# A gated attention and expert kernel: x loaded features first, and normalised there with mean and deviation spread along the free axis

## The chip, the cores and the metric

One core of one Trainium2 chip runs the whole program. The metric is the device time of one execution in microseconds, as the median of several runs. Engines are called PE (matmul; PEld is its weight load), DVE (VectorE), ACT (ScalarE), POOL (GpSimd) and SP (SyncE, which here only issues DMAs).

## The reference, cut to what matters

32 batches of 256 tokens with 512 features; 16 heads of 32; 32 experts.

```python
xn = (x - mean(x)) / sqrt(var(x) + 1e-5)
q, k, v = xn @ Wq + bq, ctx @ Wk + bk, ctx @ Wv + bv
attn = softmax(q_h @ k_h.T / sqrt(32))                # per head
x = x + tanh(g_xattn) * ((attn @ v_h) @ Wo + bo)
xn2 = (x - mean(x)) / sqrt(var(x) + 1e-5)
probs = softmax(xn2 @ gate_w.T + gate_b, axis=tokens) # 8 top tokens per expert
merged = sum over an expert's tokens of val * xn2
x = x + tanh(g_ffn) * scatter(val * (gelu(merged @ w1) @ w2))
```

## The kernel before, in words

Two stages follow each other. In the first (`attention_and_routing`, to about 1400 us) every engine runs `step(b, g, k)` for b = -1 to 33, where g is b // 4 and k is b % 4. A step has 16 head steps s. At head step s, PE makes the scores of head s of batch b (L768, into `S`), the four transposes of the exponentials of head s - 2 (L778, into `TP`), at s = 2, 6, 10, 14 the products with v (L790, into `O`), and then a quarter of one projection: at s = 0 to 3 the queries of batch b + 1 (`project_T` with `w_q`, `xT`), at 4 to 7 the output of batch b - 1 (`w_o`, `oT`), at 8 to 11 the keys of b + 1 (`w_k`, `cT`), at 12 to 15 its values (`w_v`, `cT`). DVE takes the maxima (L599), ACT the exponentials (L395), which PE needs two head steps later. What each engine does beside that stands in `step` by head step and is executed in the written order. There is no scheduler: the order is the code's, and engines wait for each other by semaphores (`after`).

Projections are made in two halves: each operand is kept as a rounded high half (index 0) and the rest, the low half (index 1), and three of the four products are added.

For x of batch b + 2 the step b does this: DVE's statistics at s = 0, 1 (`norm_sums`, L514), ACT's first guess of the inverse deviation at s = 2 (`norm_guess`), DVE's correction at s = 4 (`norm_step`, L524 to L530) and the normalising line at s = 7 (`norm_apply`, L535, x - mean times inverse deviation, tokens on the partitions). PE turns x (`turn_tiles`, L721, 2 x 4 transposes of `xt` into the PSUM bank `M`) at s = 10 and 12, and DVE takes both halves of `xT` from `M` (`both_halves`, L550, L552) at the same head steps. The context comes from the host with features first (`ct`); DVE splits it at s = 2 and 6 (`split_ctx`, L542, L544).

The second layer norm (LN2, tile `ln2`, data `x2`) works on batch b - 1: residual at s = 6 and 8 (L571), statistics at 7 and 9, step at 11, line at 12; PE turns x2 at s = 13 and 14, also through `M`. POOL loads x again into `x2` (L322), adds a bias to it (L340) and stores the sums (L343). The spread denominators `rden` are DVE's at s = 8 and 0 (`invert`); PE turns them at s = 9 and 1 (`spread`), ACT copies them to `o_n` (`scale`), after which `rden` is free until the next `invert`. At k = 1 a routing part for four batches uses `lg`, `picked`, `pickedT` and, as `merged`, again `rden`.

SP issues, in this order per step: fills of `q_stack` j = 0, 1, the load of ct, fills j = 2, the load of xt, twelve fills of `k_stack`, then q and k fills of j = 3. Each fill is one DMA of 128 KB.

The second stage (`experts_and_combine`) streams the expert weights through the `ring`, which lies over tiles of the first stage.

Of the kernel before, what the change touches and what calls it, by code (L numbers as in the profile page):

```python
# [13 lines left out]
F32 = mybir.dt.float32  # L14
F32R = mybir.dt.float32r
ACT = mybir.ActivationFunctionType
AX = mybir.AxisListType
# [111 lines left out]
def attention_and_routing(nc, st, sh, w1, w2, x, ctx, wq, wk, wv, wo, bo, consts, x2_dram, merged_dram, picked_dram):  # L129
# [16 lines left out]
    xt = sh.over("xt", merged_at, [P, TT, D])  # L146
    xT = sh.over("xT", merged_at + TT * D, [P, 2, KC, T], F32R)
    ct = sh.over("ct", biases_at, [P, KC, T])
    cT = sh.over("cT", biases_at + TT * D, [P, 2, KC, T], F32R)
# [15 lines left out]
    x2T_last = sh.over("x2T_last", merged_at + (NG - 2) * KC * P, [P, KC, T])  # L165
    x2T = [x2T_own[:, qq, :, :] for qq in range(GB - 1)] + [x2T_last]
    lg = sb("lg", [P, T])
    picked = sb("picked", [P, T])
    pickedT = sb("pickedT", [P, TT, P])
    merged = rden[:].rearrange("p q h d -> p (q h d)")  # L170
    mergedT = sh.m_raw[:, NG - 1, :, :, :].rearrange("p k a e -> p k (a e)")
# [22 lines left out]
    x_in = sem("x_in")  # L194
    load_w = [sem(f"load_{n}") for n in ("wq", "wk", "wv", "wo")]
# [47 lines left out]
    def _(sp):  # L243
# [14 lines left out]
        def step(b, g, k):  # L258
            prep = has(b, -1, B - 1)
            if prep:  # L260
                after(sp, q_lo, 2 * (b + 2))
                for j in range(2):
                    after(sp, score, H * b + 4 * j + 4)
                    fill_stack(j, q_stack, 0, (0, 1, 0, 1), q_in[j])
# [3 lines left out]
            if has(b, -2, B - 2):  # L268
                after(sp, cT_lo, 2 * (b + 2))
                sp.dma_start(ct[:], ctx[b + 2]).then_inc(c_in, 16)  # L270
# [3 lines left out]
            if has(b, -2, B - 3):  # L274
                after(sp, xT_mm, 2 * (b + 3))
                load(xt, x[b + 3], x_in)
# [15 lines left out]
        sp.dma_start(raw[2], wv).then_inc(load_w[2], 16)  # L292
        sp.dma_start(bo_row, bo.rearrange("(a n) -> a n", a=1)).then_inc(bo_in, 16)
        sp.dma_start(raw[3], wo).then_inc(load_w[3], 16)
        sp.wait_ge(xT_mm, 2)
        load(xt, x[1], x_in)
# [80 lines left out]
    def _(act):  # L377
# [40 lines left out]

        def take_v(b, i, par):
            after(act, v_mm, 2 * b + i + 1)  # L420
            after(act, pv, 4 * (b - 1))
            copy(v[:, par, i, :], A[i][:, :]).then_inc(v_out, 1)
# [11 lines left out]
        def step(b, g, k):  # L434
            attn, prep, fin, ahead = has(b, 0, B), has(b, -1, B - 1), has(b, 1, B + 1), has(b, -2, B - 2)
            routing = has(b, GB + 1, B + 2) and k == 1
            for s in range(H):
# [7 lines left out]
                if s == 2 and routing:  # L445
                    after(act, r_t, g)
                    copy(pickedT[:].rearrange("p a t -> p (a t)"), M[:, 0:TT * P]).then_inc(r_tout, 1)
# [3 lines left out]
                if s == 5 and routing:  # L451
                    after(act, r_mt, g)
                    after(act, m_out, 16 * (g - 1))
                    copy(mergedT[:].rearrange("p a t -> p (a t)"), M[:, :]).then_inc(r_mtout, 1)
                if s == 9 and attn:
                    scale(b, 0)
                if s in (13, 14) and fin:
# [7 lines left out]
                if s == 15 and fin and k == 0:  # L465
                    after(act, lg_mm, g)
                    after(act, r_dve, N_RDVE * (g - 1))
                    nc.scalar.activation(lg[:], M[:, 0:T], ACT.Identity, bias=gb).then_inc(lg_out, 1)
# [21 lines left out]
                if s == 0 and routing:  # L490
                    after(act, r_max, g)
                    nc.scalar.activation(lg[:], lg[:], ACT.Exp, bias=rt[:, 0:1], accum_out=rt[:, 1:2]).then_inc(r_exp, 1)
# [19 lines left out]
    def _(dve):  # L512
        def norm_sums(n, t, src, tile, s_sum, s_mom):
            nc.vector.bn_stats(tile[:, 6 * t:6 * t + 6], src[:, t, :]).then_inc(s_sum, 1)  # L514
            if t == TT - 1:
                after_apart(dve, s_sum, 2 * n + 2, passed)
                for t in range(TT):
                    nc.vector.bn_aggr(tile[:, 12 + 2 * t:14 + 2 * t], tile[:, 6 * t:6 * t + 6]).then_inc(s_mom, 1)

        def norm_step(n, tile, guess, s_step):  # L520
# [9 lines left out]
            nc.vector.tensor_tensor(tile[:, 30:32], tile[:, 28:30], y, ALU.mult).then_inc(s_step, 1)  # L530

        def norm_apply(n, src, tile, s_step, s_out, dst=None):
            after(dve, s_step, 4 * n + 4)
            for t in range(TT):
                nc.vector.tensor_scalar((src if dst is None else dst)[:, t, :], src[:, t, :], tile[:, 12 + 2 * t:13 + 2 * t],  # L535
                                        tile[:, 30 + t:31 + t], ALU.subtract, ALU.mult).then_inc(s_out, 1)
# [10 lines left out]
        def both_halves(n, i, dst, fill, hi, lo):  # L547
# [6 lines left out]
                                    ALU.subtract).then_inc(lo, 1)  # L554

# [600 lines left out]
```

## Time and profile before

| what | us |
|---|---|
| median of 3 runs (lowest, highest) | 2128.03 (2124.01, 2131.38) |
| profiled execution | 2130.24 |
| its span | 2128.4 |
| PE busy | 1843.2 (87%) |
| DVE busy | 1224.9 (58%) |
| ACT busy | 956.7 (45%) |
| mean share of the DMA engines, slices 2 to 25 of 40 | 0.4 to 0.7 |
| the same, slices 28 to 40 | 0.9 or more |

The span is from the first instruction to the last. Busy is the time in which at least one instruction of an engine ran; matmuls overlap, so that a group's busy time divided by its count is less than the duration of one. "idle before" is an engine's idle time just ahead of an instruction, with what ended it. In the timeline a row is a start, a duration and an instruction, and x4 says that four alike are merged in it.

### The profile page before, as it was taken

The numbers are of one execution on the slowest core, as the hardware profiler recorded it, in microseconds if no ns is written. First come the engines' busy times: TensorE is split into PE (matmuls) and PEld (weight loads), VectorE is DVE, ScalarE is ACT, GpSimd is POOL, SyncE is SP. The second block draws the span as 40 slices with busy tenths as digits, with TensorE's granted clock in tenths as the row PEclk, the third lists the DMA queues.
The fourth block names the chain that finished last, engine by engine and source line by source line (L and its number), as shares of the span: only waits on it lengthen the run. The fifth ranks groups of instructions, "written<-read, shape, count | busy, mean of one in ns | idle before, by whom it ended". The sixth has DMA issues, their size and how long they took to land.

```text
span 2128.4 us, 38516 instructions
## 1 busy us (share of the span) xinstructions
PE 1843.2 (87%) x13626; PEld 1307.8 (61%) x13626; DVE 1224.9 (58%) x2501; ACT 956.7 (45%) x3069; POOL 147.0 (7%) x196
## 2 busy tenths in 40 slices
PE   6999999999999999999999999968666667667654
PEld 5788888888888888888888888732111111111123
DVE  5788788788878888888878877641000000000025
ACT  3667666666667667666666666630000000000000
POOL 0010011010010010001001101100000000000000
PEclk9999999999999999999999999979888888888875
DMA  7466566565565656556655655779999999999999
GB/s 219 114 165 159 132 153 171 142 155 147 153 158 147 159 151 153 143 149 165 154 135 142 167 145 147 229 288 416 428 426 426 429 427 425 429 428 424 428 345 397
DMA packets 102488, 519.93 MB, mean 244 GB/s; under 512 B 23005, under 2 KB 23261, under 8 KB 78366
## 3 DMA queue, kind: packets, MB, share of 16 engines
q1 hardware_dynamic: 85772, 459.70, 66.1%
q0 software_dynamic: 11856, 40.38, 5.6%
q10 hardware_dynamic: 4698, 17.76, 2.1%
q8 instruction: 94, 1.54, 0.3%
q14 instruction: 68, 0.56, 0.1%
HBM read 344.99 MB, written 38.40 MB: 180 GB/s over the span
## 4 chain that ended last, share of the span: by engine, by line
PE 66%; DMA 22%; DVE 7%; issue 2%; ACT 1%; SPq 1%; POOL 0%; DVEq 0%; ACTq 0%
DMA ring<-L_ffn_w_in 21%; PE A L729 17%; PE A L738 15%; PE TP L778 9%; PE O L790 6%; PE S L768 5%; PE A L1082 5%; PE M L721 3%; DVE xr L1051 2%; PE M L748 1%; PE A L1085 1%; SPq L106 1%; DVE negmax L599 1%; PE M L833 1%; PE M L895 1%
## 5 line engine op out<-in xcount | busy, mean ns | idle before, releaser
L395 ACT ACTIVATE pr<-S,negmax 128x256 f32<-128x256 f32 x1024 | 477.0, 472 | 446.7 <-DVE negmax L599 438.4
L599 DVE TENSOR_REDUCE negmax<-S 128x2 f32<-128x512 f32 x512 | 351.0, 686 | 189.4 <-PE S L768 185.0
L778 PE MATMUL TP<-ident,pr 128*128 128x128 f32 x2048 | 308.1, 273 | 1.1 <-ACT pr L395 1.0
L1082 PE MATMUL A<-ring,hT 128*32 128x512 f32 x1024 | 182.1, 876 | 113.7 <-DMA ring<-L_ffn_w_in 110.5
L778 PEld LDWEIGHTS TP<-ident,pr 128*128 128x128 f32 x2048 | 237.5, 141 | 1.9 <-ACT pr L395 1.2
L729 PE MATMUL A<-xT,w_q 128*128 128x256 f32 x1536 | 218.1, 293 | 3.8 <-DVE w_q L689 3.8
L729 PE MATMUL A<-cT,w_k 128*128 128x256 f32 x1536 | 216.0, 291 | 4.3 <-DVE cT L544 3.0
L768 PE MATMUL S<-k_stack,q_stack 128*128 128x256 f32 x1024 | 211.7, 288 | 8.4 <-issue 3.3
L738 PE MATMUL A<-w_o,oT 128*128 128x512 f32 x768 | 210.4, 409 | 0.7 <-DVE oT L590 0.6
L738 PE MATMUL A<-w_v,cT 128*128 128x512 f32 x768 | 208.4, 407 | 0.0
L729 PEld LDWEIGHTS A<-xT,w_q 128*128 128x128 f32 x1536 | 194.8, 194 | 16.5 <-issue 12.4
L395 ACT ACTIVATION_READ_ACCUMULATOR pr<-S,negmax 128x1 f32 x1024 | 204.4, 200 | 0.0
L1037 DVE COPY part<-A 128x512 f32<-128x512 f32 x32 | 22.1, 691 | 304.7 <-PE A L1085 304.7
L729 PEld LDWEIGHTS A<-cT,w_k 128*128 128x128 f32 x1536 | 193.1, 192 | 5.1 <-issue 3.6
L768 PEld LDWEIGHTS S<-k_stack,q_stack 128*128 128x128 f32 x1024 | 173.5, 191 | 35.9 <-issue 15.4
L1082 PEld LDWEIGHTS A<-ring,hT 128*32 128x32 f32 x1024 | 46.7, 152 | 224.5 <-issue 220.5
L1034 DVE COPY hT<-TP 128x512 f32<-128x512 f32 x32 | 22.1, 691 | 263.7 <-PE TP L1074 263.7
L612 DVE COPY pT<-TP 128x512 f32<-128x512 f32 x256 | 173.9, 679 | 0.0
L738 PEld LDWEIGHTS A<-w_o,oT 128*128 128x128 f32 x768 | 134.8, 189 | 38.0 <-issue 13.2
L1065 PE MATMUL S<-ring,m 128*32 128x512 f32 x1024 | 128.0, 639 | 30.6 <-DMA ring<-L_ffn_w_in 29.3
L379 ACT ACTIVATE pT<-TP 128x512 f32<-128x512 f32 x256 | 152.5, 596 | 1.1 <-PE O L790 1.1
L738 PEld LDWEIGHTS A<-w_v,cT 128*128 128x128 f32 x768 | 134.9, 189 | 25.8 <-issue 3.3
(137 smaller groups left out, 2089.3 us busy)
## 6 DMA issues: line engine op xcount, KB each, us to landing
ring<-L_ffn_w_in SPq DMA_DIRECT2D x136, 1024.0 KB, 27.2
ring<-L_ffn_w_in SPq DMA_DIRECT2D x30, 4096.0 KB, 34.6
q_stack<-qk SPq DMA_DIRECT2D x512, 128.0 KB, 2.3
k_stack<-qk SPq DMA_DIRECT2D x512, 128.0 KB, 2.4
xt<-x_in SPq DMA_DIRECT2D x32, 512.0 KB, 3.6
ct<-ctx_in SPq DMA_DIRECT2D x32, 512.0 KB, 3.8
x<-x_in POOLq DMA_DIRECT2D x32, 512.0 KB, 4.9
x_scratch<-x POOLq DMA_DIRECT2D x32, 512.0 KB, 3.2
```

Source lines behind the costliest of these rows:

```text
L379: return nc.scalar.activation(dst, src, ACT.Copy)
L395: last = nc.scalar.activation(pr[:, s % 2, q, :], S[s % 2][:, T * q:T * q + T], ACT.Exp, bias=negmax[:, s % 2, q:q + 1], accum_out=den[:, ...
L599: nc.vector.reduce_max(negmax[:, s % 2, :], S[s % 2][:, :].rearrange("p (q t) -> p q t", q=TT), axis=AX.X, negate=True).then_inc(maxed, 1)
L612: nc.vector.tensor_copy(pT[:, hh % 4, :, :].rearrange("p a t -> p (a t)"), TP[hh % 2][:, :]).then_inc(pT_dve, 1)
L721: last = turn(bank[:, T * c + P * t:T * c + P * t + P], src[:, t, P * (2 * i + c):P * (2 * i + c) + P], ident[:])
L729: last = mm(A[i][:, T * c:T * c + T], w[:, hw, k, P * (2 * i + c):P * (2 * i + c) + P], act_T[:, ha, k, :], start=(n == 0 and k == 0), sto ...
L738: last = mm(A[i][:, :], act_T[:, ha, k, P * i:P * i + P], w[:, hw, k, :], start=(k == 0 and n == 0), stop=(k == KC - 1 and n == 2))
L768: last = mm(S[s % 2][:, T * qt:T * qt + T], q_stack[:, s, P * qt:P * qt + P], k_stack[:, s, :], start=True, stop=True)
L778: last = turn(TP[hh % 2][:, T * kt + P * qt:T * kt + P * qt + P], pr[:, hh % 2, qt, P * kt:P * kt + P], ident[:])
L790: last = mm(O[32 * c:32 * c + 32, T * (j % 2):T * (j % 2) + T], v[:, vp, kt, DK * (4 * j + c):DK * (4 * j + c) + DK], pT[:, c, kt, :], sta ...
L1065: last = mm(HP[n][B * c:B * c + B, :], m[:, n, k, :], ring[:, PER * n + k, D * c:D * c + D], start=(k == 0), stop=False, skip_group_check= ...
L1082: last = mm(OP[n][B * c:B * c + B, :], hT[:, n, s, B * c:B * c + B], ring[:, PER * n + KC + c, D * s:D * s + D], start=(s == 0), stop=(s = ...
```

## The change

x comes a second time from the host, with features first (`xf`, laid out like the context), and is loaded into the tile `xt` (called `xf_raw` in this form). PE no longer turns x. With features on the partitions, a token's mean and inverse deviation lie along the free axis and are the same on every partition. So LN1's statistics are still taken with tokens on the partitions (`x_nat`, which shares its tile with ct, now loaded in turns), and the step writes the inverse deviations next to the means (`ln1` columns 12 to 15). SP sends these 128x4 values to a small DRAM tensor and reads them back onto all partitions (`rows`, 128x512, over `lg` and `pickedT`). ACT sorts them into 256 means and 256 deviations over the spread denominators (`flatten_rows`, at s = 9, behind `scale`). DVE subtracts and multiplies (`centre`, `stretch`, two tensor_tensors of 128x512 each, at s = 10), ACT copies the high half (`high_half_x`, s = 11, 128x1024), DVE makes the low half (`low_half_x`, s = 14, two of 128x512).

The context is no longer loaded two steps ahead, and no longer split at s = 2 and 6: its load follows the statistics of x, its high half is one copy of ACT at s = 5, its low half two operations of DVE at s = 6 and 7. LN2's step moves on DVE from s = 11 to s = 12, in front of its line. PE's waits for `xT_lo` ahead of its turns of x2 and of the denominators go.

The diff, cut to its core; the first part is SP's, then ACT's, DVE's and, at the end, PE's:

```diff
         def step(b, g, k):
             prep = has(b, -1, B - 1)
+            ahead = has(b, -1, B - 2)
+            if ahead:
+                after(sp, xT_lo, 2 * (b + 2))
+                sp.dma_start(xf_raw, xf[b + 2]).then_inc(xf_in, 16)
+            if has(b, 0, B - 1):
+                after(sp, n1_sum, min(2 * (b + 3), 2 * B))
+                sp.dma_start(ct[:], ctx[b + 1]).then_inc(c_in, 16)
+            if ahead:
+                after(sp, n1_step, 4 * (b + 3))
+                after(sp, rows_in, 16 * (b + 1))
+                sp.dma_start(rows_dram, ln1[:, 12:12 + 2 * TT]).then_inc(rows_out, 16)
...
+            if ahead:
+                after(sp, rows_out, 16 * (b + 2))
+                after(sp, r_m, g if k else g - 1)
+                sp.dma_start(rows[:].rearrange("p a t -> p (a t)"),
+                             rows_dram.rearrange("(a p) j -> a (p j)", a=1).broadcast_to([P, 2 * T])).then_inc(rows_in, 16)
...
+        def high_half_ctx(n):
+            after(act, c_in, 16 * (n + 1))
+            after(act, v_mm, 2 * n)
+            copy(cT[:, 0, :, :].rearrange("p k t -> p (k t)"), ct[:].rearrange("p k t -> p (k t)")).then_inc(cT_hi, 2)
+        def flatten_rows(n):
+            after(act, rows_in, 16 * n)
+            copy(spread_rows.rearrange("q (j t p) -> q j t p", j=2, t=TT), row).then_inc(rows_flat, 1)
+        def high_half_x(n):
+            after(act, n1_out, 2 * (n + 1))
+            after(act, q_mm, 2 * n)
+            copy(xT[:, 0, :, :].rearrange("p k t -> p (k t)"),
+                 xf_raw.rearrange("p k t -> p (k t)")).then_inc(xT_hi, 2)
...
+        def centre(n, i):
+            after(dve, xf_in, 16 * n)
+            after(dve, rows_flat, n)
+            nc.vector.tensor_tensor(chunk(i), chunk(i), spread_row(0), ALU.subtract).then_inc(centred, 1)
+        def stretch(n, i):
+            after(dve, centred, 2 * n)
+            nc.vector.tensor_tensor(chunk(i), chunk(i), spread_row(1), ALU.mult).then_inc(n1_out, 1)
+        def low_half_x(n, i):
+            after(dve, xT_hi, 2 * n + 2)
+            after(dve, q_mm, 2 * n)
+            nc.vector.tensor_tensor(xT[:, 1, 2 * i:2 * i + 2, :], xf_raw[:, 2 * i:2 * i + 2, :],
+                                    xT[:, 0, 2 * i:2 * i + 2, :], ALU.subtract).then_inc(xT_lo, 1)
...
-                if s in (10, 12) and ahead:
-                    after(dve, q_mm, 2 * (b + 2))
-                    both_halves(b + 2, (s - 10) // 2, xT, xT_mm, xT_hi, xT_lo)
+                if s == 10 and ahead:
+                    for i in range(2):
+                        centre(b + 2, i)
+                if s == 10 and ahead:
+                    for i in range(2):
+                        stretch(b + 2, i)
+                if s == 14 and ahead:
+                    for i in range(2):
+                        low_half_x(b + 2, i)
...
-                if s == 11 and fin:
-                    norm_step(b - 1, ln2, n2_guess, n2_step)
+                if s == 12 and fin:
+                    norm_step(b - 1, ln2, n2_guess, n2_step, ln2[:, 30:32])
...
-                if s == 7 and ahead:
-                    norm_apply(b + 2, xt, ln1, n1_step, n1_out)
...
-                if s == 10 and ahead:
-                    after(pe, n1_out, 2 * (b + 3))
-                    after(pe, o_scale, 2 * b + 1)
-                    turn_tiles(xt, 0, xT_mm)
-                if s == 12 and ahead:
-                    after(pe, xT_lo, 2 * (b + 2) + 1)
-                    turn_tiles(xt, 1, xT_mm)
```

On PE, head steps 10 to 13 of a batch read as follows before (`O` are the products with v, `x_57` is the tile x2):

```order
L790 MATMUL O<-pT,v 32x256 x8
L721 MATMUL M<-ident,xt 128x128 x4
L729 MATMUL A<-cT,w_k 128x256 x12
L768 MATMUL S<-k_stack,q_stack 128x256 x2
L778 MATMUL TP<-ident,pr 128x128 x4
L729 MATMUL A<-cT,w_k 128x256 x12
L768 MATMUL S<-k_stack,q_stack 128x256 x2
L778 MATMUL TP<-ident,pr 128x128 x4
L721 MATMUL M<-ident,xt 128x128 x4
L738 MATMUL A<-w_v,cT 128x512 x6
```

The same stretch on PE after the change:

```order
L878 MATMUL O<-pT,v 32x256 x8
L817 MATMUL A<-cT,w_k 128x256 x12
L856 MATMUL S<-k_stack,q_stack 128x256 x2
L866 MATMUL TP<-ident,pr 128x128 x4
L817 MATMUL A<-cT,w_k 128x256 x12
L856 MATMUL S<-k_stack,q_stack 128x256 x2
L866 MATMUL TP<-ident,pr 128x128 x4
L826 MATMUL A<-w_v,cT 128x512 x6
```

Both groups of four transposes of `xt` are gone, and the rest stands in the same order.

On DVE, from the maximum of head step 10 to LN2's line at step 12, before:

```order
L599 TENSOR_REDUCE negmax<-S 128x2
L550 CAST xT<-M 128x512
L552 TENSOR_TENSOR xT<-M,xT 128x512
L599 TENSOR_REDUCE negmax<-S 128x2
L562 SCALAR_TENSOR_TENSOR qk<-A,pack,qk 128x256 x2
L612 COPY pT<-TP 128x512
L586 TENSOR_TENSOR o_n<-O,o_n 128x512
L524 SCALAR_TENSOR_TENSOR ln<-ln 128x2
...
L599 TENSOR_REDUCE negmax<-S 128x2
L550 CAST xT<-M 128x512
L552 TENSOR_TENSOR xT<-M,xT 128x512
L535 TENSOR_SCALAR x_57<-x_57,ln 128x512 x2
```

The same stretch on DVE after (`rden` holds the sorted rows, `xt` x with features first):

```order
L678 TENSOR_REDUCE negmax<-S 128x2
L621 TENSOR_TENSOR xt<-xt,rden 128x512 x2
L626 TENSOR_TENSOR xt<-xt,rden 128x512 x2
L678 TENSOR_REDUCE negmax<-S 128x2
L641 SCALAR_TENSOR_TENSOR qk<-A,pack,qk 128x256 x2
L691 COPY pT<-TP 128x512
L665 TENSOR_TENSOR o_n<-O,o_n 128x512
L678 TENSOR_REDUCE negmax<-S 128x2
L570 SCALAR_TENSOR_TENSOR ln<-ln 128x2
...
L581 TENSOR_SCALAR x_57<-x_57,ln 128x512 x2
```

Four tensor_tensors on SBUF tiles stand in step 10, the pair that read PSUM at step 12 is gone, and the maximum of step 12 now comes ahead of LN2's step.

SP's queue for one batch before, from the fills of j = 0:

```order
L247 DMA q_stack<-qk 32x1024 x8
L270 DMA ct<-ctx_in 128x1024
L247 DMA q_stack<-qk 32x1024 x4
L256 DMA xt<-x_in 128x1024
L247 DMA k_stack<-qk 32x1024 x12
L247 DMA q_stack<-qk 32x1024 x4
L247 DMA k_stack<-qk 32x1024 x4
```

And after, from the step's first load:

```order
L270 DMA xt<-xf_in 128x1024
L273 DMA ct<-ctx_in 128x1024
L277 DMA rows_scratch<-ln 128x4
L254 DMA q_stack<-qk 32x1024 x4
L285 DMA rows<-rows_scratch 128x512
L254 DMA q_stack<-qk 32x1024 x4
L295 DMA ct<-x_in 128x1024
L254 DMA q_stack<-qk 32x1024 x4
L254 DMA k_stack<-qk 32x1024 x12
L254 DMA q_stack<-qk 32x1024 x4
L254 DMA k_stack<-qk 32x1024 x4
```

Two loads and the way of the rows to DRAM come ahead of the first fill; the way back stands between the fills of j = 0 and j = 1.

## Rows read from the trace of the kernel before

**Rows 1.** Busy time by stretch: window, length, each engine's busy time, clock, DMA

```profile
core 0: us, PE busy (x) PEld busy (x) DVE busy (x) ACT busy (x) POOL busy (x), PEclk, DMA share, GB/s
500.00:900.00 400.00, 398.13 (x3224) 341.14 (x3223) 328.30 (x675) 269.91 (x890) 34.83 (x40) 1.00 0.61 153
...
1340.00:2000.00 660.00, 466.15 (x2871) 156.57 (x2870) 98.25 (x218) 79.61 (x200) 24.50 (x41) 0.84 0.98 404
```

**Rows 2.** Waits, 100 to 1250 us: engine, line, releaser: us, times, longest

```profile
PEld M L721 <- DVE x L535: 17.6, 27, 2.3
...
DVE negmax L599 <- PE S L768: 139.2, 180, 3.0
```

**Rows 3.** Chain that ended last, steps 10 and 12, one projection elsewhere: start, us, what

```profile
575.42 0.58 PE M L721 x4
576.01 1.44 PE A L729 x12
...
580.24 0.44 PE M L721 x4
...
1238.60 1.63 PE A L729 x12
```

**Rows 4.** Groups on DVE by form, 500 to 900 us: busy us, mean ns

```profile
L590 DVE TENSOR_TENSOR oT<-o_n,oT 128x512 fp32r<-128x512 f32 x20 | 13.6, 680 | 0.0
...
L552 DVE TENSOR_TENSOR xT<-M,xT 128x512 fp32r<-128x512 f32 x19 | 13.1, 691 | 0.7
L550 DVE CAST xT<-M 128x512 fp32r<-128x512 f32 x19 | 13.0, 685 | 12.4 <-PE M L721 12.4
...
L542 DVE CAST cT<-ct 128x512 fp32r<-128x512 f32 x19 | 9.5, 500 | 0.0
L535 DVE TENSOR_SCALAR xt<-xt,ln 128x512 f32<-128x512 f32 x18 | 8.9, 535 | 0.0
```

**Rows 5.** Timeline of ACT at the program's start: a weight's high half

```profile
7.91 2.00 ACT L497 ACTIVATE w_q<-qk 128x1024 fp32r<-128x1024 f32 x2 [0.19 <-DMA qk<-L_xattn_Wq_in]
```

**Rows 6.** Timeline of head steps 9 to 13 in a batch without a GpSimd add

```profile
573.50 0.59 ACT L379 ACTIVATE o_n<-M 128x512 f32<-128x512 f32 x1
...
574.06 0.66 DVE L599 TENSOR_REDUCE negmax<-S 128x2 f32<-128x512 f32 x1
...
577.28 0.40 PE L768 MATMUL S<-k_stack,q_stack 128*128 128x256 f32 x2
...
577.72 0.69 DVE L599 TENSOR_REDUCE negmax<-S 128x2 f32<-128x512 f32 x1 [0.19 <-PE S L768]
...
578.33 0.86 DVE L562 SCALAR_TENSOR_TENSOR qk<-A,pack,qk 128x256 fp32r<-128x256 f32 x2
...
580.40 1.23 PEld L738 LDWEIGHTS A<-w_v,cT 128*128 128x128 f32 x6
...
582.46 1.23 PEld L738 LDWEIGHTS A<-w_v,cT 128*128 128x128 f32 x6
...
582.89 0.99 DVE L535 TENSOR_SCALAR x<-x,ln 128x512 f32<-128x512 f32 x2
...
583.94 0.42 PEld L721 LDWEIGHTS M<-ident,x 128*128 128x128 f32 x4 [0.25 <-DVE x L535]
```

**Rows 7.** GpSimd's add, PE's load of x2 behind it; durations; landing of POOL's reload

```profile
537.13 2.53 POOL L340 TENSOR_TENSOR x<-x,res_bias 128x512 f32<-128x512 f32 x2 [4.39 <-DMA x<-x_in]
...
543.16 0.42 PEld L721 LDWEIGHTS M<-ident,x 128*128 128x128 f32 x4 [0.37 <-DVE x L535]
...
L526 DVE TENSOR_TENSOR ln<-ln x54: 160/161/1216, 118.1 to 1244.0; 128x2 f32<-128x2 f32 x54
...
DMA to landing us min/median/max: 3.7/4.9/7.9
```

**Rows 8.** Timeline: SP's last K fills, ACT's exponentials of step 6; landing of ct

```profile
554.91 2.41 SPq L247 DMA_DIRECT2D k_stack<-qk  x4
...
564.74 0.47 ACT L395 ACTIVATE pr<-S,negmax 128x256 f32<-128x256 f32 x1 [1.00 <-DVE negmax L599]
...
DMA to landing us min/median/max: 3.6/3.8/4.0
```

## Prediction of the time after the change

> **What bounds the kernel now.** I read the busy times by stretch first. From 500 to 900 us, in the middle of the attention stage, PE is busy 398.1 of 400 us at a granted clock of 1.00, DVE 328.3, ACT 269.9, and DMA has a share of 0.61; from 1340 us on it is DMA that stands at 0.98 [rows 1]. So there are two bounds: PE's instruction stream up to about 1400 us, the stream of expert weights behind it. The waits say the same from the other side: DVE idles 139.2 us (180 times between 100 and 1250 us) for the scores PE makes, while the one wait that PE's weight loads have on another engine and that is worth a name is the one for `x` of LN2's normalising line, 17.6 us in 27 batches, at worst 2.3 us [rows 2]. Third, the chain of waits: two of its pieces per batch are the turns of x at head steps 10 and 12 [rows 3]. From batch to batch it is 40.8 us (PE's load of x2 at 543.16 and 583.94 [rows 6, 7]), so 2.55 us for a head step.
>
> **What PE loses.** Eight transposes of `xt` go from each batch. Their price is not 8 times their duration, since they are pipelined; it is what the chain gains when they go. At step 12 the four take 0.44 us of the chain. At step 10 they take 0.58 us, but the projection behind them then takes 1.44 us, where one that stands directly behind the PV matmuls takes 1.63 us [rows 3]; so 0.58 + 1.44 - 1.63 = 0.39 us goes there. 0.83 us per batch, in the 30 batches with head steps (b = 0 to 29) that do it: 30 x 0.83 = 24.9 us.
>
> **The wait for LN2.** PE's turn of x2 at step 13 waits for DVE's normalising line. In the quiet batch of [rows 6] PE could load at 582.46 + 1.23 = 583.69 and loads at 583.94. DVE's order after: `max(10)` at 574.06, then the four new tensor_tensors. The nearest row is a subtraction of two SBUF tiles of the same size, 680 ns [rows 4]; operations queued on DVE start some 0.60 us apart (577.72 and 578.33 [rows 6]), and an estimated 0.15 us goes where the second pair waits for the first. They start at 574.66, 575.26, 576.10 and 576.70 and end at 577.4. The scores of step 11 now end at 577.28 + 0.40 - 0.39 = 577.3 [rows 6]: `max(11)` starts as soon as it can. Then two K halves (0.86 [rows 6]), the pT copy, the O product (0.6 each), `max(12)` at 580.0, and only then the norm step (four operations of 0.16 us, 0.75 with gaps, an estimate) and the line itself, 0.99 us: ready at about 582.4. PE now asks at 583.69 - 0.83 = 582.87. A wait of 0.25 us becomes 0.4 us to spare, because 2 x 0.69 us from PSUM (copy and subtraction of xT) no longer stand between step and line.
>
> In batches with a GpSimd add the wait is longer: DVE's step is held until the add ends, and PE's load comes 6.03 us after the add's start (537.13 and 543.16 [rows 7]). After the change the add's 2.53 us, the rest of the step (0.6) and the line (1.0) make 4.1 us, and PE asks 0.83 us earlier: waits of up to 6.03 - 4.1 - 0.83 = 1.1 us vanish, and longer ones shrink by as much; the longest, 2.3 us, keeps 1.2, and I count 2 us for it and the few like it. Of 17.6 us in 27 batches [rows 2] 15.6 us would go, 17 us over 30 batches. The bounds are 0 (DVE arrives no earlier) and 19.5 us (17.6 x 30/27). I take 14 us: 0.5 MB more per batch from DRAM and 0.25 MB of spread rows can make GpSimd's reload land later, which is what starts the add.
>
> **DVE and ACT as wholes.** DVE per batch loses two casts (0.50), four half copies (0.685 and 0.691, two each) and two normalising lines (0.535): 4.82 us; it gains four tensor_tensors of 0.68 and two of 0.69 us: 4.10 us [rows 4]. ACT gains two copies of 128x1024 (1.00 each by the weight copies at the start [rows 5]) and the sorting copy of 512 (0.60 by the copy of `o_n` [rows 6]; it reads every fourth word, so up to twice that): 2.6 us a batch on a share of 67%, so some 74%. Neither becomes the bound; the question is the moment. ACT's sorting copy stands behind the exponentials and `o_n` of step 9 (573.50 + 0.6) and ends near 574.7, when DVE reaches it after `max(10)`: no wait, or 0.6 us at twice the price. What is queued behind that wait on DVE is `max(11)` and the K half of step 11, and PE's V projection of step 12 waits for that half. It is ready at 578.9; PE asks at 580.40 - 0.83 = 579.6. So 0.7 us of cover, and beyond it every microsecond is PE's.
>
> **SP's queue.** The batch's first loads can't go before SP has issued the last K fills: 554.91 + 2.4 = 557.3, head step 3. Then xf and ct follow (0.6 us each). ct lands in 3.8 us alone [rows 8], so at about 562.3; behind xf at most twice that, 566. ACT has 1.00 us of idle time before the exponentials of step 6 (564.74 [rows 8]) and puts its 1.00 us copy there. Normally this is free; at the late end ACT's copy ends at 567 and the K projection of step 8 would wait some 0.7 us. The rows leave when LN1's step is done (step 4) and are read at step 9, five steps or 13 us later. Between lie two issues, four fills (2.4 us) and two landings. Even at 3.8 us each, all in series, that is 11.2 us. The fill behind the spread rows waits for the scores of step 7 anyway, and the load of natural x behind it takes the place of ct's. Step -1, before the first scores, has no cover for the two landings and the tensor_tensors in front of the K halves: 0 to 4 us, once; I take 1 us. Behind 1340 us nothing changes: the stream starts earlier by what attention gains.
>
> **Sum.** 24.9 + 14 - 1 = 38 us. The profiled execution took 2130.2 us (span 2128.4 and 1.8 around it), so 2092; the median of the runs is 2.2 us under it: 2091 after rounding up for small waits. With all LN2 waits gone 2085, with a third of them kept and a late ct now and then 2100.
>
> **Rivals.** (1) DVE gains nothing at step 12: four tensor_tensors stand in step 10, `max(12)` has moved ahead of the norm step, and the wait stays. Only PE's instructions go: 24.9 - 1 = 24 us, 2104. For it speaks that only 0.4 us is spare; against it that the removed PSUM pair lies exactly between step and line.
>
> (2) Slower: the port that DVE shares with GpSimd. The trace shows the lock: a tensor_tensor of two columns takes 161 ns in the middle and 1216 at worst, when a GpSimd add runs [rows 7]. On the clock of [rows 6] the add would start 6.03 us before PE's load, about 577.9; the last new tensor_tensor is issued at 576.7. So the add would have to come 1.2 us early, or DVE that much late; GpSimd's reload lands in 4.9 us, at the fastest in 3.7 [rows 7]. One add in front (1.27 us) costs PE 1.27 - 0.7 = 0.6 us a batch, 18 us: 2109. Both adds in front (2.53 us) cost 1.8 us, 54 us: 2145. The gain is eaten up when step 10 is late by 0.7 + 1.27 = 2 us in every batch. Of this the Trainium skill, "SBUF — State Buffer", section "Who interferes with whom", says that a VectorE instruction with two SBUF inputs contends with a GpSimd instruction that reads SBUF, and that whichever is issued first has the shared port for its whole duration. By that rule each of the four additions can be caught. The stretched row agrees with it.
>
> (3) ct lands behind xf late in every batch: 0.7 x 30 = 21 us back, 2112. The half-megabyte landings vary between 3.6 and 4.0 us [rows 8], which speaks against it.
>
> (4) The time does not follow PE's instructions, because the ring of score, maximum, exponential and turn is what turns over: 2128. DVE's 139 us of waiting for scores [rows 2] speaks against it.
>
> **How the numbers follow.** Forecast (2084 to 2100) 0.60; rival 1 (2100 to 2107) 0.20; one caught add or late ct (2107 to 2116) 0.09; no change 0.05; both adds or another stall of step 10 over 2 us 0.06. A measurement here can tell about 0.3%, 6.4 us, from no change, so faster means under 2121.6: 0.88; within 0.06; slower 0.06. The range of 2083 to 2112 leaves out the last cases and a little at either end.
>
> **What would show it.** In the profile after: PE still busy over 99% between 500 and 900 us, with batches 39.5 to 39.8 us apart; no turn of `xt` in the chain; the wait for LN2's `x` down from 17.6 us to under 4; the four tensor_tensors ended before GpSimd's add; the sorting copy done before DVE has finished `max(10)`. I am wrong if PE's projections show idle time in front that DVE or ACT ended (V at step 12, K at step 8), if a new tensor_tensor lasts over 1.2 us on average, or if PE's busy share in that stretch falls below 97%.

## The result, and the profile after

| kernel | median us | lowest, highest | profiled execution, span |
|---|---|---|---|
| before (4 runs beside it) | 2127.2 | 2124.01, 2131.38 | 2130.24, 2128.4 |
| after (4 runs) | 2094.26 | 2092.59, 2095.37 | 2095.37, 2093.3 |

The ratio is 0.983, with a 95% interval of 0.9813 to 0.9847: 33 us between the medians, 34.9 us between the two profiled executions, where 38 us were forecast for the profiled pair and 2091 us for the median.

Busy time by stretch after the change, columns as in [rows 1]:

```profile
500.00:900.00 400.00, 399.39 (x3231) 342.85 (x3230) 331.83 (x679) 302.17 (x940) 35.50 (x41) 1.00 0.67 174
```

PE is busy 399.4 of 400 us, 1.3 us more than in [rows 1]. So the attention stage is still PE's instruction stream, now nearly without a gap. ACT took 32 us more per 400 us, a share of 76% where some 74% were forecast.

The waits of the changed kernel from 100 to 1220 us, columns as in [rows 2]:

```profile
PEld M L809 <- ACT x2T L400: 8.6, 21, 0.4
...
DVE xt L621 <- ACT rden L400: 5.7, 27, 0.2
...
PEld M L809 <- DVE x L581: 2.1, 5, 0.8
```

The wait for LN2's line, 17.6 us in 27 batches in [rows 2], is 2.1 us in 5 batches. DVE's wait for ACT's sorting copy is 0.2 us in each batch. `x2T` is ACT's copy of the turned half of x2 out of `M`, which PE's second turn of x2 (step 14) waits for.

The chain that ended last, steps 10 to 13 of one batch (start, duration, what):

```profile
645.04 1.00 PE O L878 x16
646.04 1.63 PE A L817 x12
...
652.53 1.40 PE A L826 x6
653.93 0.44 PE M L809 x4
```

No turn of x is left. The K projection (L817) stands right behind the PV products and takes the 1.63 us that [rows 3] show for that position.

One batch in the timeline, the stretch that answers to [rows 6]:

```profile
684.24 1.15 ACT L400 ACTIVATE rden<-rows 128x512 f32<-128x512 f32 x1
...
684.58 0.69 DVE L678 TENSOR_REDUCE negmax<-S 128x2 f32<-128x512 f32 x1 [0.18 <-PE S L856]
...
685.49 1.29 DVE L621 TENSOR_TENSOR xt<-xt,rden 128x512 f32<-128x512 f32 x2 [0.21 <-ACT rden L400]
...
686.81 1.29 DVE L626 TENSOR_TENSOR xt<-xt,rden 128x512 f32<-128x512 f32 x2
...
688.63 0.87 DVE L641 SCALAR_TENSOR_TENSOR qk<-A,pack,qk 128x256 fp32r<-128x256 f32 x2
...
690.13 1.23 PEld L826 LDWEIGHTS A<-w_v,cT 128*128 128x128 f32 x6
...
690.61 0.68 DVE L678 TENSOR_REDUCE negmax<-S 128x2 f32<-128x512 f32 x1
...
692.06 1.00 DVE L581 TENSOR_SCALAR x<-x,ln 128x512 f32<-128x512 f32 x2
...
693.47 0.60 PEld L809 LDWEIGHTS M<-ident,x 128*128 128x128 f32 x4
```

Two covers are to be read here; a cover is the time by which something may come later before another engine loses by it. The K half of step 11 ends at 688.63 + 0.87 = 689.50, and PE's V projection loads at 690.13, so 0.63 us is spare. LN2's line ends at 693.06, and PE loads x2 at 693.47: 0.41 us is spare, and PE doesn't wait. GpSimd's add of this batch starts at 688.40, 0.30 us behind the end of the last new tensor_tensor.

### The profile page after: what moved, and what is told of

It is laid out like the page before. It is cut to its first block, busy times and chain, and to the rows that moved or that the text cites. A ratio compares the mean times of both kernels' runs of the same rounds, so it can differ in the third digit from the quotient of the medians.

```text
span 2093.3 us, 38322 instructions
## 1 busy us (share of the span) xinstructions
PE 1807.9 (86%) x13378; PEld 1281.3 (61%) x13378; DVE 1206.3 (58%) x2439; ACT 1044.1 (50%) x3162; POOL 147.2 (7%) x196
## 4 chain that ended last, share of the span: by engine, by line
PE 68%; DMA 23%; DVE 4%; issue 2%; ACT 1%; SPq 1%; POOL 0%; DVEq 0%; ACTq 0%
DMA ring<-L_ffn_w_in 22%; PE A L817 17%; PE A L826 17%; PE TP L866 10%; PE O L878 6%; PE S L856 6%; PE A L1160 4%; PE M L809 2%; DVE xr L1129 2%; PE M L836 1%; SPq L106 1%; PE A L1163 1%; PE M L912 1%; PE M L974 1%; DVE negmax L678 1%
## 5 line engine op out<-in xcount | busy, mean ns | idle before, releaser
L1160 PE MATMUL A<-ring,hT 128*32 128x512 f32 x1024 | 173.5, 839 | 114.5 <-DMA ring<-L_ffn_w_in 112.2
L817 PE MATMUL A<-cT,w_k 128*128 128x256 f32 x1536 | 216.3, 291 | 4.3 <-DVE cT L590 3.0
L817 PE MATMUL A<-xT,w_q 128*128 128x256 f32 x1536 | 216.6, 291 | 3.8 <-DVE w_q L777 3.8
L817 PEld LDWEIGHTS A<-cT,w_k 128*128 128x128 f32 x1536 | 192.8, 192 | 17.5 <-issue 15.9
L817 PEld LDWEIGHTS A<-xT,w_q 128*128 128x128 f32 x1536 | 193.3, 192 | 16.5 <-issue 12.4
```

The source lines that it names most:

```text
L817: last = mm(A[i][:, T * c:T * c + T], w[:, hw, k, P * (2 * i + c):P * (2 * i + c) + P], act_T[:, ha, k, :], start=(n == 0 and k == 0), sto ...
L1160: last = mm(OP[n][B * c:B * c + B, :], hT[:, n, s, B * c:B * c + B], ring[:, PER * n + KC + c, D * s:D * s + D], start=(s == 0), stop=(s = ...
```

## The experiments

Each was timed beside runs of the kernel before on the same chip (medians of before 2127.3 to 2129.1). "Period" is the distance between two sorting copies of ACT in neighbouring batches with no routing between: 39.94 us in an undisturbed batch of the changed kernel.

### PE's turns put back

```diff
+                if s in (10, 12) and has(b, 0, B - 2):
+                    after(pe, o_scale, 2 * b + 1)
+                    for j in range(4):
+                        turn(M[:, P * j:P * j + P], ident[:], ident[:])
```

> The changed kernel with eight transposes per batch put back on PE at head steps 10 and 12 (of the identity, into the same bank, read by nobody), nothing else. Theory 1 (PE's instruction stream is the bound and the transposes' share of it is 0.83 us a batch): 30 x 0.83 = 25 us come back, 2094 + 25 = 2119 (2116 to 2122), and PE's wait for LN2's line stays away. Theory 2 (the gain came from DVE, which no longer takes x from PSUM, and the transposes were hidden in PE's pipeline): 2094 to 2098.

Measured: 2116.64 us (2112.67 to 2120.64), ratio 0.9942 [0.9928, 0.9956], 22.4 us above the changed kernel. The eight transposes work on the unit matrix and nobody reads them. The chain of this kernel shows them where those of x stood:

```profile
656.50 0.59 PE M L903 x4
657.09 1.44 PE A L817 x12
...
661.31 0.44 PE M L903 x4
```

The period is 40.74 us, 0.80 more than without them, by 30 batches 24 us. So PE's instructions are the time here, at the price that the chain gave (0.83 us a batch). This kernel has the eight transposes but no wait for LN2's line from 100 to 1240 us, and is 12.4 us faster than the kernel before: that is what the rest of the change is worth.

### Each part of the change alone

LN2's step back at step 11, x still features first (edit of the changed kernel):

```diff
-                if s == 12 and fin:
+                if s == 11 and fin:
                     norm_step(b - 1, ln2, n2_guess, n2_step, ln2[:, 30:32])
```

> The changed kernel with LN2's step back at head step 11. Theory 1: the line still ends where it did or up to 0.1 us later, since DVE's work up to it is the same; only the maximum of step 12 comes 0.8 us later where GpSimd's add holds the step, and PE has more than a microsecond before it needs the exponentials: 2094 (2092 to 2098). Theory 3 (the move of the step is what took the wait away): 2094 + 10 = 2104, with the wait for LN2's line back at 10 us or more.

Measured: 2113.73 us (2111.78 to 2113.9), ratio 0.9926 [0.9914, 0.9939], 19.5 us above the changed kernel. That was not expected. The same move alone in the kernel before:

```diff
-                if s == 11 and fin:
+                if s == 12 and fin:
                     norm_step(b - 1, ln2, n2_guess, n2_step)
```

> The kernel before with one part of the change alone: LN2's step on DVE at head step 12, behind the maximum and behind the two halves of xT, where it is no longer held by GpSimd's add. Theory 1: the order of DVE in a quiet batch stays as long as it was, so waits of 0.3 us stay; where the add comes late (0.8 to 2.3 us of waiting) the wait falls to some 0.3 us. PE's chain loses only what a wait has over 0.22 us; of 12 us some 8 go: 2127 - 8 = 2119 (2115 to 2124), the wait of PE's weight loads down from 17.6 to about 8 us. Theory 2 (the wait is the pair of PSUM operations, not the add): no change, 2127.

Measured: 2122.89 us (2120.41 to 2124.7), ratio 0.9975 [0.9965, 0.9986], 6.2 us below the kernel before and inside the range. The wait for LN2's line is 12.8 us in 27 batches, at worst 0.8, where about 8 us were expected: the long waits went, the short ones stayed. x features first without the move gives 2129.05 - 2113.73 = 15.3 us, the move without x 6.2 us, both together 33 us: each part is worth more with the other in place. Why is the question of the next runs.

In the run with the step at 11, the waits of PE name another copy, ACT's `x2T`, ahead of the second turn of x2 (step 14):

```profile
PEld M L809 <- ACT x2T L400: 24.3, 21, 1.4
...
PE M L809 <- ACT x2T L400: 14.3, 21, 0.9
```

In its timeline (DVE alone) the step's four small operations stand in front of the maximum of step 12:

```profile
619.35 0.15 DVE L570 SCALAR_TENSOR_TENSOR ln<-ln 128x2 f32<-128x2 f32 x1
619.54 1.18 DVE L572 TENSOR_TENSOR ln<-ln 128x2 f32<-128x2 f32 x1
620.75 0.17 DVE L574 TENSOR_SCALAR ln<-ln 128x2 f32<-128x2 f32 x1
620.95 0.16 DVE L576 TENSOR_TENSOR ln<-ln 128x2 f32<-128x2 f32 x1
621.03 0.68 DVE L678 TENSOR_REDUCE negmax<-S 128x2 f32<-128x512 f32 x1
```

My first reading was that the maximum of step 12, `max(12)`, is 0.65 us late (four operations that take 0.65 us together when nothing stretches them), that ACT's exponentials, copies and at last `x2T` follow it in order, and that nothing is spare on that way: 30 x 0.65 = 19.5 us, just the loss. It fitted to the digit, and it was wrong.

### A delay of the maximum without LN2's step

```diff
+                if s == 12 and fin and attn:
+                    nc.vector.reduce_max(rt[:, 3:4], res_bias[:, 0:512], axis=AX.X)
                 if attn:
                     after(dve, score, H * b + s + 1)
```

> The changed kernel with one instruction added on DVE in each batch, ahead of the maximum of head step 12: a reduction over 512 columns that no one reads; the LN2 step stays where the change puts it. Operations queued on DVE start 0.60 us apart, so everything behind it is 0.60 us late. Theory 1 (the loss of 19.5 us with the LN2 step at step 11 came from max(12) being 0.65 us late, and the chain from there over ACT's queue to the copy of x2T and PE's turn at step 14 has nothing to spare): 30 x 0.60 = 18 us more than the changed kernel, some 2112, and PE waits for ACT's x2T. Rival (that loss came from the LN2 step's own place, where it can be held by GpSimd's add, and a delay of max(12) has about 0.4 us of cover, the wait that the LN2 line does not have): 30 x 0.2 = 6 us, 2100, and the wait that grows is that for DVE's LN2 line.

Measured: 2099.68 us (2098.11 to 2099.97), ratio 0.9861 [0.9844, 0.9879], 5 to 6 us above the changed kernel, as the rival has it. The period is 40.14 us, 0.20 longer. LN2's line is waited for in all 27 batches:

```profile
PEld M L811 <- DVE x L581: 8.1, 27, 0.6
```

and in a batch (PE's loads) the first load of x2 waits 0.27 us for it, the second 0.57 us for `x2T`:

```profile
696.91 0.42 PEld L811 LDWEIGHTS M<-ident,x 128*128 128x128 f32 x4 [0.27 <-DVE x L581]
...
699.33 0.42 PEld L811 LDWEIGHTS M<-ident,x 128*128 128x128 f32 x4 [0.57 <-ACT x2T L400]
```

The size is the rival's, the way is the first theory's: the chain that ended last runs from `max(12)` over ACT's queue to the copy of `x2T` and PE's second turn.

```profile
694.49 0.61 DVE negmax L680
...
698.79 0.50 ACT x2T L400
...
699.33 0.66 PE M L811 x4
```

Counted from the second V projection's start, PE reaches the scores behind the first turn 0.05 us later than in the batch of the changed kernel shown above (1.89 against 1.84 us), and the second turn 0.21 us later (3.90 against 3.69). So the wait for LN2's line costs 0.05 us, and `x2T` brings the loss to 0.2.

The half dose, with `res_bias[:, 0:224]`:

> The same with a reduction over 224 columns, by its size some 0.3 us instead of 0.60. Theory 1 (nothing to spare): 30 x 0.3 = 9 us more than the changed kernel, some 2103, half of what the long one costs. Rival (0.4 us of cover): nothing that can be told from the changed kernel, 2094.

Measured: 2092.12 us (2090.72 to 2095.49), ratio 0.9833 [0.9818, 0.9849], and a period of 39.94 us: no loss. In its timeline the maximum comes 0.29 us after the added reduction's start:

```profile
689.83 0.38 DVE L677 TENSOR_REDUCE rt<-res_bias 128x1 f32<-128x224 f32 x1
690.12 0.68 DVE L680 TENSOR_REDUCE negmax<-S 128x2 f32<-128x512 f32 x1
```

So 0.29 us late costs nothing and 0.60 us late costs 0.20: the way from `max(12)` over `x2T` has a cover of 0.4 us. LN2's line happens to have about as much to spare (0.41 us), but that is another path. A late maximum explains some 0.25 of the 0.65 us a batch. Where was the rest?

### GpSimd's add made short

The distances of the sorting copies in the run with the step at 11 are not even: 40.2 to 41.5 us. The timeline above lies in a batch of 41.23 us, where the second operation of the step takes 1.18 us instead of 0.16: GpSimd's add (618.16 to 620.70) runs through it. So I shortened that add to two columns, which leaves the bias out of the other 510, first in the kernels before and after:

```diff
-    last = nc.gpsimd.tensor_tensor(x2[:, q, t, :], x2[:, q, t, :], res_bias[:], ALU.add)
+    last = nc.gpsimd.tensor_tensor(x2[:, q, t, 0:2], x2[:, q, t, 0:2], res_bias[:, 0:2], ALU.add)
```

> The kernel before with GpSimd's bias addition on 2 of 512 columns, so that its add lasts a fraction of 1.27 us (the bias is left out of the other columns). Theory 1 (the wait for LN2's line is DVE's step held by the add): waits over 0.4 us vanish, the longest is some 0.4, and with it most of the chain's 12 us: 2129 - 9 = 2120 (2116 to 2123), and the runs lie closer together than the 8 us of the kernel before. Theory 2 (DVE is late by its own work): no change, 2127 to 2130.

Measured, before with the short add: 2113.27 us (2112.45 to 2117.87), ratio 0.9937 [0.9923, 0.995], 15 us less and below the range. Near 1280 us, ahead of the last batches, 13.0 us are gained, at the first matmul of the experts 17.5 us (1411.29 against 1428.77): the waits were worth more than the 9 us expected, and some 4 us lie at the end of the stage. The wait for LN2's line shrinks to this:

```profile
PEld M L721 <- DVE x L535: 6.8, 27, 0.3
```

> The changed kernel with the same short addition. Theory 1: hardly anything is held there any more; PE's 2.1 us of waiting for LN2's line go, 2093 (2090 to 2095). Rival (the four new tensor_tensors lose time to the add): 2085 or less.

Measured, after with the short add: 2088.12 us (2087.12 to 2089.98), ratio 0.9815 [0.9801, 0.9828], below its range and above the rival's. A repeat of the changed kernel beside it:

> The changed kernel once more, beside the next three on one chip. All theories: 2094 (2091 to 2098), 0.983 of the kernel before.

Measured: 2093.6 us (2093.14 to 2094.24), ratio 0.984 [0.9827, 0.9854]. The sorting copies of the 28 batches in between take 1155.8 us with the short add and 1157.4 us without it, and in the changed kernel the longest of 112 new tensor_tensors takes 694 ns. So the add doesn't lie on them; it lies at the end of the attention stage, where the first matmul of the experts comes 4.2 us earlier with the short add (1386.97 against 1391.12).

Then the short add together with the step at 11:

> The changed kernel with the LN2 step back at head step 11 (which alone gave 2113.7) and GpSimd's addition shortened to two columns, so the bias is left out of the others. In the run with the step at 11 the sorting copies stand 40.2 to 41.5 us apart where they are 39.9 in the changed kernel, the longer ones where GpSimd's add lies on the step and stretches one of its operations to 1.2 us. Theory 2 (two parts: 0.27 us per batch because max(12) is 0.65 us late, of which the cover takes the rest; and what the add holds the step, and with it max(12)): the second part goes, batches are 40.2 us apart throughout, 30 x 0.27 = 8 us above the changed kernel with the short addition (2088), so 2096. Theory 1 as it stood (max(12) late has no cover, the add has no part in it): 2088 + 19.5 = 2107.

Measured: 2097.09 us (2095.51 to 2097.76), ratio 0.9844 [0.983, 0.9857], and 40.22 us from batch to batch throughout. DVE in its timeline:

```profile
612.92 0.15 DVE L570 SCALAR_TENSOR_TENSOR ln<-ln 128x2 f32<-128x2 f32 x1
613.11 0.16 DVE L572 TENSOR_TENSOR ln<-ln 128x2 f32<-128x2 f32 x1
...
613.59 0.68 DVE L678 TENSOR_REDUCE negmax<-S 128x2 f32<-128x512 f32 x1
```

That settles the 19.5 us. From the third to the last sorting copy, 28 batches take 1176.1 us with the step at 11 and 1157.4 us in the changed kernel: 18.7 us. With the short add in both they take 1163.8 and 1155.8 us: 8.0 us, or 0.28 us a batch, which is what the 0.65 us of the step itself exceeds its cover of some 0.4. The other 10.7 us is the add, which holds the step and, behind it on DVE, `max(12)`. At step 12 the maximum goes first, and the add has mostly ended when the step comes.

### The sorting copy made longer

```diff
+            after(act, q_mm, 2 * n)
+            copy(xT[:, 0, 0:2, :].rearrange("q j (t p) -> q j t p", t=TT), row).then_inc(rows_flat, 1)
             copy(spread_rows.rearrange("q (j t p) -> q j t p", j=2, t=TT), row).then_inc(rows_flat, 1)
...
-            after(dve, rows_flat, n)
+            after(dve, rows_flat, 2 * n)
```

> The changed kernel with a second strided copy of 512 on ACT just ahead of the sorting copy (1.15 us more before DVE can subtract). Theory 1: DVE's step 10 is 1.1 us late; in batches with a GpSimd add at that moment the second multiplication meets the add and is held another 1.2 us. The K half of step 11 has 0.6 us to spare before PE's V projection, so quiet batches lose 0.5 us and caught ones 1.8: mean 1.1 us, 30 x 1.1 = 34 us, 2128 (2110 to 2135), with PE idle in front of the V projection on the K half's line. Rival (step 10 of DVE has no one waiting within 2 us): 2094 to 2097.

Measured: 2118.07 us (2115.76 to 2118.32), ratio 0.9946 [0.9933, 0.9958], 24 us above the changed kernel, inside its range but 10 us under the value. DVE waits 1.3 us at worst in place of 0.2, and PE's loads for the V projection of step 12 wait in each batch:

```profile
DVE xt L623 <- ACT rden L400: 33.5, 27, 1.3
...
PEld A L828 <- DVE qk L643: 17.1, 28, 1.5
```

The second copy delays the tensor_tensors by about 1.0 us (33.5 / 27 less the 0.2); 0.63 us of it is covered, so that PE's loads wait 0.41 us in 23 batches. In the five in which the add holds a multiplication (2.4 us for the pair instead of 1.3) they wait some 1.5 us. The period is 40.58 us without such a hold, 0.64 us longer than in the changed kernel, and 41.67 to 42.03 us with one. The chain of such a batch (the one from 615 us) runs once more from `max(12)` over `x2T`: 1.0 us late, less a cover of 0.4. That only five batches were caught, where about half was reckoned with, is why 24 us were lost and not 34. So the chain that rival 2 names exists, with about the cover that the prediction gave it; in the changed kernel nothing pushes it that far.

### The start and the end

At the start, step -1 has no cover for the new order on DVE: in the profile after, the V projection waits 2.9 us for a K half. This moves the sorting and the tensor_tensors of that one step back (b = -1 only):

```diff
-                if s == 9 and ahead:
+                if s == (9 if b >= 0 else 13) and ahead:
                     flatten_rows(b + 2)
...
-                if s == 10 and ahead:
+                if s == (10 if b >= 0 else 14) and ahead:
                     for i in range(2):
                         centre(b + 2, i)
```

(`stretch` likewise, and `high_half_x` from s = 11 to 14.)

> The changed kernel with the rows of step -1 sorted, and its x normalised, behind the K halves instead of in front of them (only in that step, before the first scores). Theory: PE's wait of 2.9 us in front of the first V projection goes, and the first scores come 0 to 2.5 us earlier, as far as the K fills have landed: 2092 (2090 to 2095), the lower end only if DVE's work behind it (w_o's low half) isn't late. Rival: the first scores stay at 45.4 us, since the K fills set them: 2094.

Measured: 2090.75 us (2090.54 to 2092.95), ratio 0.9828 [0.9814, 0.9841]. The first scores come at 42.92 us, against 45.41 in the profile after; but in the repeat of the changed kernel as it is, timed beside this run, they come at 42.80 us, and the V projection waits 1.3 us and not 2.9. So the start of the changed kernel varies by as much as this move was to gain. With the move the V projection waits no longer, but PE waits 1.6 us for the K fills behind it, as the rival has it. The first expert matmul stands at 1391.03 us, against 1391.12 in the repeat. The 2.9 us between the medians are under what can be told apart; the run is inconclusive, and in the attention stage the profile shows no gain.

At the end, the add of the last batch stands in PE's way. In the changed kernel GpSimd's queue and PE read:

```profile
1344.94 0.59 POOL L364 DMA_DIRECT2D x_scratch<-x  x1 [27.52 <-DVE x L650]
1345.52 0.53 POOL L343 DMA_DIRECT2D x<-x_in  x1
1350.22 2.67 POOL L361 TENSOR_TENSOR x<-x,res_bias 128x512 f32<-128x512 f32 x2 [4.17 <-DMA x<-x_in]
```

```profile
1353.22 1.12 PE L809 MATMUL M<-ident,x 128*128 128x128 f32 x4 [2.25 <-DVE x L581]
```

The reload stands behind a store that waited 27.52 us, though the tile it fills was last used four batches before. This issues it ahead (for b = B - 1, with the start as above):

```diff
+                early = isinstance(b, int) and b == B - 1 and k != 0
+                if early:
+                    load_again(b, k, g)
                 after_apart(pool, x2_sum, 2 * b, passed_pool)
```

> The changed kernel with two moves of work, nothing left out: at the start the order of the run with the start moved (2090.75), and at the end GpSimd issues the reload for the last batch before it waits to store the batch before, not behind that store. In the changed kernel that reload is issued at 1345.5 and its add runs 1350.2 to 1352.9, with PE's last but one turn of x2 2.5 us behind it. Expected: the add starts right behind the store, some 4 us earlier, PE's wait of 2.5 us goes, and with the following steps up to 4 us of the attention stage's end: 2087 with the moved start. If that add stands on no path to the end: 2090.75 again.

Measured: 2088.82 us (2088.41 to 2091.16), ratio 0.981 [0.9796, 0.9824].

```profile
1344.79 0.54 POOL L367 DMA_DIRECT2D x_scratch<-x  x1 [28.17 <-DVE x L653]
1345.35 2.52 POOL L361 TENSOR_TENSOR x<-x,res_bias 128x512 f32<-128x512 f32 x2
```

The add comes 4.9 us earlier, PE's wait shrinks from 2.25 to 0.52 us, and the first expert matmul stands at 1387.50, 3.6 us earlier than in the repeat. This version is ahead of both kernels, by 0.2% of the changed one; so small a step is carried by the timeline more than by the times.

## Why the prediction was right, and where it was not

**The bound** held: PE 99.8% busy from 500 to 900 us, and 22.4 us come back when only PE's eight transposes do. Rival 4, by which the time doesn't follow PE, falls with that.

**What PE loses** was forecast at 0.83 us a batch, 24.9 us, and came out at 0.80 us by the period with and without the turns, 24 us.

**The wait for LN2** went as forecast in kind (17.6 to 2.1 us, "under 4"), and was mis-sized. Of the terms of the sum this is the step that failed: "15.6 us would go, 17 us over 30 batches", of which 14 us were taken; about 12 came. It counted the idle time of PE's weight loads as time of the chain. Loads run ahead of matmuls, so that a short wait of theirs is not a wait of PE. A batch of the kernel before shows both, first PE's loads, then its chain:

```profile
671.46 0.42 PEld L721 LDWEIGHTS M<-ident,x 128*128 128x128 f32 x4 [0.33 <-DVE x L535]
```

```profile
667.67 0.44 PE M L721 x4
...
671.56 0.55 PE M L721 x4
```

The wait of 0.33 us lengthens the turn by 0.55 - 0.44 = 0.11 us, so 0.22 us of a wait is free; the wait of 0.27 us that cost 0.05 in the run with the added reduction says the same. Of 17.6 us that leaves an estimated 17.6 - 27 x 0.22 = 11.7 us, 13 us over 30 batches, about 12 of which went. Two runs agree. With the turns put back the wait is gone and the time is 12.4 us under the kernel before. With the short add in the kernel before, PE's load of `rden` in the routing near 1280 us, ahead of the stage's last batches, comes 13.0 us earlier (1277.50 against 1290.49), 0.65 us of it from the start. The period shows the same: 39.94 us where 39.5 to 39.8 were forecast.

**What LN2's move does** was seen only in part. The prediction let it bring the step nearer to its line and take the PSUM pair from between. What it missed is the maximum: with x features first and the step still at 11, DVE's queue holds `max(12)` behind the step, the step is held by GpSimd's add, and ACT's queue hands that on to `x2T` and PE's turn at step 14. That is 19.5 us, more than the whole term counted (of the 18.7 us in 28 batches 8.0 come without the add), and rival 1 (DVE gains nothing at step 12) did not describe it either: its 2104 us kept the old wait, where leaving the step would have made a new one, 2113.7 us.

**DVE's schedule** came out within 0.2 us: 0.41 us to spare ahead of the x2 load (0.4 forecast), 0.63 us ahead of the V projection (0.7). From the last tensor_tensor's issue to the add it is 0.98 us in the batch shown, where 1.2 was forecast, and counted from its end 0.30 us. None was stretched. So rival 2 (one or both adds caught) did not happen; its margin is thin, and the run with the longer sorting copy shows its price. Of the port the Trainium skill, "SBUF — State Buffer", section "Who interferes with whom", says that the engine whose instruction was issued first keeps it for that instruction. The 1.18 us of a two-column operation under the add, and 0.16 us with the short add, agree with that.

**ACT's new copies** came at the dear end and were covered. Groups on ACT and DVE after, 500 to 900 us (busy us, mean ns, idle before):

```profile
L400 ACT ACTIVATE pT<-TP 128x512 f32<-128x512 f32 x78 | 46.5, 596 | 0.1
...
L400 ACT ACTIVATE rden<-rows 128x512 f32<-128x512 f32 x10 | 11.5, 1146 | 0.0
...
L400 ACT ACTIVATE cT<-ct 128x1024 fp32r<-128x1024 f32 x10 | 11.0, 1096 | 0.0
```

```profile
L606 DVE TENSOR_TENSOR cT<-ct,cT 128x512 fp32r<-128x512 f32 x20 | 14.9, 744 | 0.0
```

The three copies come to 3.3 us a batch (the third, of x, takes 1056 ns), where 2.6 were forecast. The claim that the sorting copy is done before DVE has finished `max(10)` missed by 0.2 us, and the cover took that: 0.63 us is what was left.

**SP's queue** held. The transfers' medians from issue to landing:

```profile
xt<-xf_in SPq DMA_DIRECT2D x27, 512.0 KB, 3.9
ct<-ctx_in SPq DMA_DIRECT2D x27, 512.0 KB, 4.6
rows<-rows_scratch SPq DMA_DIRECT2D x28, 256.0 KB, 4.1
...
rows_scratch<-ln SPq DMA_DIRECT2D x27, 2.0 KB, 2.0
```

ct lands in 4.6 us behind xf, where 3.8 to twice that were allowed, and no K projection waits for it; rival 3 falls.

**The start** cost nothing that can be seen at the first scores of the profiled pair (45.36 before, 45.41 after): the V projection waits 2.9 us, and a wait of 3.02 us for the K fills is gone. 1 us was taken, from bounds of 0 to 4. As the first scores of the changed kernel come at 42.80 us in the repeat, a term of 1 us can neither be shown nor refuted here.

**The sum.** In the profiled pair the first expert matmul moves from 1428.77 to 1391.95 us, 36.8 us, which 24 + 12 explain. Behind it 1.7 us are given back: 699.6 us from there to the end before, 701.4 after. "Behind 1340 us nothing changes" is not refuted by that, since the same stretch takes 698.9 to 701.4 us in the kernels of these experiments, which leave it alone; what makes it vary stays open. So the 3.1 us between the 38 forecast and the 34.9 measured are, roughly, 2 us of LN2's wait, 1 us of PE's turns and 1.7 us of the DMA stage, less the 1 us that the start did not cost in this pair.

## What to carry to other kernels

Price pipelined work, and waits of an engine that runs ahead, by what the chain gains without them, not by their own duration or idle time. When work leaves the engine that is the bound, look at the queues that feed it: a small operation in front of the one that others wait for takes over the bound as soon as the gap it hid in closes, so the order there belongs to the same change. And when a delay times a count explains a loss to the digit, give the delay alone, in two doses, before believing it.

## Not expected of the hardware

ACT's copy of 512 words read at every fourth word takes 1146 ns, nearly twice the 596 ns of a copy of as many from neighbouring ones. DVE's subtraction into `cT` takes 744 ns, where the same kind into `xT` takes 685, and where it took 692 ns itself in the kernel before; the runs don't say why. Four values from each of 128 partitions, 2 KB in all, take 2.0 us to DRAM, half of what the half megabyte of xf takes (3.9 us), and come back onto all partitions in 4.1 us.
